# Matmuls that nobody reads, in TensorE's waits at both ends of a conditioned linear-attention kernel

### Which function is being tuned?

```python
xn = layer_norm(x, norm_g, norm_b)
q = (xn @ Wq + bq).reshape(B, T, H, dh)
k = (xn @ Wk + bk).reshape(B, T, H, dh)
v = (xn @ Wv + bv).reshape(B, T, H, dh)
q = jax.nn.softmax(q, axis=-1)
k = jax.nn.softmax(k, axis=1)
ctx = jnp.einsum('bnhd,bnhl->bhdl', k, v)
y = jnp.einsum('bnhd,bhdl->bnhl', q, ctx).reshape(B, T, D)
emb_out = jax.nn.silu(emb) @ emb_W + emb_b
scale, shift = jnp.split(emb_out, 2, axis=-1)
h = layer_norm(y, sn_g, sn_b) * (1.0 + scale) + shift
h = jax.nn.silu(h) @ out_W + out_b
return x + gate_msa * h
```

### What does the change do?

Two helpers issue matmuls of 128x512 from v's high weight into `ps_yT` or `ps_v`; each is a start and a stop of its own, and no engine reads the result. In TensorE's program they stand ahead of the wait of the work that follows: 30 before k of sequence 1, 20 before q of sequence 1, 20 before y of sequence 0, 10 before the turned y of sequence 0; at the end 14, 12 and 18 before the output products of sequences 125, 126 and 127, and 8 before y of sequence 127. Nothing else changes.

```diff
+            def fill(dst, count):
+
+                for k in range(count):
+                    pe.matmul(dst[:, :, :], w_hi["v"][:, k % KC, 0:P], w_hi["v"][:, k % KC, :], start=True, stop=True)
+
+            def fill_start(count):
+
+                pe.wait_ge(gam_rdy, 1)
+                fill(ps_yT, count)
+
+            def fill_tail(count):
+
+                pe.wait_ge(v32_rdy, B)
+                fill(ps_v, count)
...
                 for b in each(n - 3):
+                    if b == 0:
+                        fill_start(10)
                     pe.wait_ge(yhat_rdy, b + 1)
...
                 for b in each(n - 1):
+                    if b == 1:
+                        fill_start(20)
                     if b >= 1:
                         pe.wait_ge(qsum_rdy, b)
                     token_proj(b, "q", ps_q, ql_rdy, q_ps)
...
                 for b in each(n - 2):
+                    if b == 0:
+                        fill_start(20)
+                    if b == B - 1:
+                        fill_tail(8)
                     pe.wait_ge(qT_in[b % 2], 16 * (b // 2 + 1))
...
                 for b in each(n):
+                    if b == 1:
+                        fill_start(30)
                     weights(b, "k")
...
                 for b in each(n - 3):
+                    if b == B - 3:
+                        fill_tail(14)
+                    if b == B - 2:
+                        fill_tail(12)
+                    if b == B - 1:
+                        fill_tail(18)
                     pe.wait_ge(sl_rdy, b + 1)
```

### Where does the old version spend its time?

The page is one execution under the profiler, slowest core; times in us unless marked ns, Lnnn a source line. Parts: engine busy times, 40 slices in busy tenths (PEclk is TensorE's granted clock), DMA queues, the critical chain, the costliest instruction groups (busy, mean ns, idle before and its releaser), DMA issues.

```text
span 1657.3 us, 41962 instructions
## 1 busy us (share of the span) xinstructions
PE 1606.8 (97%) x14453; PEld 1047.2 (63%) x14453; DVE 1361.4 (82%) x3129; ACT 1207.3 (73%) x2853; POOL 1162.2 (70%) x1174
## 2 busy tenths in 40 slices
PE   7599999999999999999999999999999999999994
PEld 5366666666666666666666666666666666666662
DVE  5488888888888888888888888888888888888883
ACT  5477777777777777777777777777777777777773
POOL 0367777777777777777777777777777777777774
PEclk9799999999999999999999999999999999999998
DMA  7257767678677676677767767667677677776653
GB/s 235 45 109 158 155 143 158 148 151 153 149 160 150 145 161 143 159 154 143 159 147 153 159 142 158 150 145 159 146 159 152 144 160 145 157 157 142 147 122 95
DMA packets 482762, 244.99 MB, mean 148 GB/s; under 512 B 413916, under 2 KB 413944, under 8 KB 482552
## 3 DMA queue, kind: packets, MB, share of 16 engines
q1 hardware_dynamic: 482496, 242.30, 68.4%
q10 hardware_dynamic: 56, 0.01, 0.0%
HBM read 108.02 MB, written 33.55 MB: 85 GB/s over the span
## 4 chain that ended last, share of the span: by engine, by line
PE 94%; issue 2%; DVE 2%; POOL 1%; ACT 1%; DMA 0%; SPq 0%; POOLq 0%
PE ps_k L290 21%; PE ps_o L290 20%; PE ps_q L290 20%; PE ps_v L290 20%; PE ps_cy L290 10%; PE ps_yT L357 3%; DMA w_v<-in_L_cond_Wv_dram 0%; POOL w_o L805 0%; POOL s_lo L828 0%; DVE w_lo_k L593 0%; DVE w_lo_v L593 0%; ACT w_o L461 0%; POOL w_q L839 0%; POOL c_lo L808 0%; DVE wmax L572 0%
## 5 line engine op out<-in xcount | busy, mean ns | idle before, releaser
L290 PE MATMUL ps_k<-xT,w_hi_k 128*128 128x128 f16 x4096 | 361.4, 220 | 8.1 <-DVE k L712 8.1
L290 PE MATMUL ps_k<-xT,w_lo_k 128*128 128x128 f16 x2048 | 353.9, 220 | 0.0
L290 PE MATMUL ps_q<-w_hi_q,xT 128*128 128x512 f16 x1024 | 327.9, 382 | 4.9 <-DVE q L657 4.9
L290 PE MATMUL ps_v<-w_hi_v,xT 128*128 128x512 f16 x1024 | 325.4, 379 | 1.6 <-DVE w_lo_v L593 1.6
L290 PEld LDWEIGHTS ps_k<-xT,w_hi_k 128*128 128x128 f16 x4096 | 317.9, 99 | 8.8 <-issue 8.5
L805 POOL TENSOR_TENSOR w_o<-w_o,embw 128x512 f32<-128x512 f32 x128 | 162.8, 1272 | 167.1 <-DVE w_o L671 167.1
L818 POOL TENSOR_TENSOR qd<-q,qmx 128x512 f32<-128x512 f32 x128 | 134.1, 1047 | 167.5 <-DVE qmx L704 167.5
L503 ACT ACTIVATE s_hi<-w_q 128x512 f16<-128x512 f32 x128 | 80.6, 630 | 214.6 <-DVE w_q L718 214.6
L472 ACT ACTIVATE ps_k<-ps_k,knb,qk_fac 128x128 f32<-128x128 f32 x512 | 219.1, 428 | 8.4 <-DVE knb L666 8.2
L290 PE MATMUL ps_o<-w_hi_o,s_hi 128*128 128x512 f16 x512 | 195.9, 383 | 11.3 <-POOL s_lo L828 11.3
L290 PEld LDWEIGHTS ps_k<-xT,w_lo_k 128*128 128x128 f16 x2048 | 202.0, 99 | 0.0
(11 more groups left out here) (134 smaller groups left out, 3887.5 us busy)
## 6 DMA issues: line engine op xcount, KB each, us to landing
xin<-in_x_dram SPq DMA_DIRECT2D x128, 256.0 KB, 4.4
embw<-in_cond_dram SPq DMA_DIRECT2D x128, 256.0 KB, 4.3
xres<-in_x_dram SPq DMA_DIRECT2D x128, 256.0 KB, 3.0
out_dram<-w_q SPq DMA_DIRECT2D x128, 256.0 KB, 4.6
xT<-x SPq DMA_TRANSPOSE x128, 5.0
embw<-in_L_cond_emb_W_dram SPq DMA_DIRECT2D x1, 2048.0 KB, 10.9
kT<-k SPq DMA_TRANSPOSE x128, 3.1
qT<-q SPq DMA_TRANSPOSE x128, 3.1
```

The lines of the kernel that those rows point to most:

```text
L290: mm = pe.matmul(out_ap, lhsT, rhs, start=(at == 0), stop=(at == total - 1))
```

### What were the times without the change?

| what | value |
|---|---|
| median of 3 runs | 1657.13 us |
| the profiled execution: its time, its span | 1659.09 us, 1657.3 us |
| busy: TensorE, VectorE, ScalarE, GpSimd | 1606.8, 1361.4, 1207.3, 1162.2 us |
| mean granted TensorE clock over the span | 0.987 |
| granted clock at 50 to 55, 75 to 80, 120 to 800, 1625 to 1630 us | 0.50, 0.57, 1.00, 0.66 |

### What did the forecast say?

TensorE, busy for 97% of the span, was taken to set the pace. Early and late gains summed to about 11 us, less 1 for the doubtful keys, giving 1647.0 us, range 1643.5 to 1651.5.

### Faster or slower?

New time over old: 0.9968, so close to no change.

The change takes 1651.20 us (median of 6 runs, 1650.55 to 1652.19) against 1656.89 us before on the same chip (6 runs, 1654.94 to 1659.14): 5.7 us less, ratio 0.9968, 95% interval 0.9956 to 0.9979. The forecast was 10.1 us less than 1657.13 us. The profiled execution took 1651.73 us, its span is 1649.9 us, and the mean granted clock rose from 0.987 to 0.997.

The account below looks back on a forecast made before the run.

Parts of the forecast that it names:

- the mechanism of the clock: After TensorE's waits, early and late, real matmuls run near the lower clock; fills nearly all fit and should keep it up.
- the output products of the last three sequences: At the kernel's end: gains of 1.9, about 1.2 (partly hidden behind the last sequence's own chain) and 1.9 us.
- the step that sequence 1's keys lie on the path and give 2.6 us: Early: VectorE stands 3.16 us for these keys, then does the chain that frees the next steps; gain 2.6 us.
- the step that the next sequence's keys give 2.2 us: Early, the keys after sequence 1's: 2.2 us more.
- a wait grown longer than its 20 fills: Wait at 76.7 us, ended by another engine: it grows, 20 fills may be too short, part of 2.2 us may be lost.
- smaller pieces: Early, beside the keys of sequence 1 and the next: about 1.5 us together.
- The step that the middle hands the early gain through unchanged: Middle of the kernel: bound by TensorE, so it passes on the early gain unchanged.
- The rival of the forecast: Clock falls despite fills, 0.43 us each; every wait overrun, some 22 us in all, 1679 us; chance of slower 0.02.

### Why was the prediction wrong?

The change brought 5.7 us where 10.1 were forecast. The direction and the mechanism of the clock were right: where the fills keep TensorE busy through a wait, the matmuls behind them run at 2.4 GHz instead of wholly or partly at 1.2 (granted clock 0.50 at 50 to 55 us and 0.66 at 1625 to 1630 us before, 1.00 in both after). The sum was wrong in its early half, by a wrong path.

**What held: the end.** Forecast were 1.9, 1.2 and 1.9 us for the output products of the last three sequences, 5.0 in all. They fell from 4.46 to 2.76, from 4.08 to 2.78 and from 4.45 to 2.76 us (the last from its first and last matmul), 4.7 together, and the stretch from the last k to the end fell from 45.98 to 41.27 us, the same 4.7. With the late fills alone the kernel took 1651.65 us against 1656.43, ratio 0.9973 (0.9960 to 0.9986). That is the main cause of the measured outcome: nearly the whole gain is the full clock in the last 40 us, where what follows waits for each output product: from the first of the three to the second the trace became 1.67 us shorter, from the second to the third 1.30, from the third to the end 1.74. The second was expected to be partly hidden, and was not.

**What failed: the step that sequence 1's keys lie on the path and give 2.6 us.** The forecast took VectorE's standing for them as the proof. The keys did get faster, from 5.29 to 2.85 us, and VectorE's 3.16 us of standing for them shrank to 0.86. But the next thing that TensorE needs, y of sequence 0, did not come sooner: 24.54 us after those keys instead of 23.81. The prediction said itself that another engine ends that wait, and then still let the chain behind it start with VectorE and the keys. The trace of GpSimd before the change shows a chain that does not wait for them: v's low part, four operations on out_W (4.94 us), about 6 us without a record, a maximum over the partitions, about 7 us without a record, and the low part of the context, which ends 0.1 us before y starts. VectorE delivers the input of that maximum, which does come behind the keys, at 63.31 us, and the maximum starts at 67.52. In the seven traces it starts 2.7 to 7.4 us after its input, but always 5.8 to 6.3 us after GpSimd's own work ahead of it, so even the slow keys were in time. Two runs show it. With the first three groups of fills taken out, the keys took 4.66 us again, y started 23.32 us after them, and the kernel took 1651.01 us, no more than with the fills. With the four operations on out_W moved from GpSimd to VectorE, y started 5.0 us earlier and the kernel took 1646.50 us (ratio 0.9931, 0.9914 to 0.9948). The 2.6 us became a longer wait: 6.10 us behind 4.48 us of fills, where 4.96 us had been.

**What followed from it: the step that the next sequence's keys give 2.2 us.** The prediction named the risk, a wait grown longer than its 20 fills, and took off 1 us for it. The risk came in full: the clock was 0.50 from 75 to 80 us, and those keys took 4.63 us instead of 4.85. Nor would 2.2 us have been there to gain: with 46 fills in that wait the clock stayed at 1.00, and the way from y to the next turned y shortened by only 1.2 us, because VectorE's own work on y, v and q then ended last. The time of that kernel was no different from the change, 1652.38 us, ratio 0.9968 (0.9955 to 0.9981).

**What was left of the early half.** The forecast had about 1.5 us more for smaller pieces, without naming them. In the trace these are the turned y of sequence 0, 0.66 us instead of 1.11, and the q behind it, 2.59 instead of 3.54: 1.4 us. With 0.2 us from the next sequence's keys, and y 0.7 us later, 0.9 us remain at the last k of the kernel. Even that is not shown to come from the fills: with the late fills alone, and none early, the same stretch was 0.7 us shorter than before. All early fills alone gave a ratio of 1.0005 (0.9994 to 1.0017): no gain that can be measured.

**The step that the middle hands the early gain through unchanged** held in the trace: counted from the keys of sequence 1, v of sequence 3 starts after 38.20 us before and 37.31 us after, and the last k of the kernel after 1558.39 and 1557.50 us: 0.89 us sooner in both places. **The rival of the forecast**, fills that run at half the clock and overrun the waits, did not occur: each group ran at 0.216 us a matmul, and 30 of them took 6.64 us.

### What carries over to other kernels?

A long matmul behind a wait can be slow only because of the wait; filling the wait pays where that matmul's end is what everything else waits for, as it was in the last 40 us here, and pays nothing where another engine's chain ends later. Before a saving is counted, go to the next wait on the path and ask which engine's instruction ends there, and then follow that engine back to see whether the saved piece is in its chain at all; a wait that the profile puts down to "issue" needs this most. When it is not, the saved time turns into more idle time, and may bring back the very slow clock that was to be avoided.

### What did the runs show of the hardware that was not expected?

GpSimd stood without a record for 5.8 to 6.3 us before and 6.7 to 7.7 us after the maximum over the partitions in every trace, some 13 us around an instruction recorded at 0.72 us, the largest piece of the wait at 76 us.

Faster keys made GpSimd slower: its four operations on out_W took 4.49 to 4.94 us where the keys of sequence 1 were slow (three kernels) and 5.39 to 5.40 us where they were fast (three kernels). What goes with it is VectorE's sum of two tables: the four operations took 4.49 us where it came after them, 4.93 and 4.94 where about 1.0 us of it ran beside them, and 5.39 to 5.40 where all of it did. VectorE paid as well: the sum took 1.52 to 1.53 us beside them, and 0.69 us where it came after them or where they had been moved to VectorE. The Trainium skill's page "GPSIMD Engine Reference", section "Specifications", says that GpSimd shares its way to SBUF with VectorE and contends with VectorE's instructions of two SBUF inputs; the sum is such an instruction, and these times agree, though no run changed the sum alone. Another instruction of this kind just ahead of it took between 0.69 and 1.65 us beside the same four operations, in no order that the traces explain.

How long the clock stays low after a wait differs between kernels: the same first output product at the end, unfilled, took 4.46 us before the change, after a wait of 3.76 us, and 5.29 us with the early fills alone, after one of 4.13.
